# A two-layer graph network on one core: the first layer's experts finish their rows in the slots and scatter them to token order

## The chip, the cores and the metric

One Trainium2 chip, one core. The metric is the device time of one execution in microseconds, as the median of several runs. All matrix products are in fp32.

## The reference

```python
# N = 3125 rows of D = 256, 50000 edges (src, dst); a layer adds to x twice
xn = layernorm(x)
x = x + gnn0(xn, src, dst) + mix0(xn)
x = x + ffn0(layernorm(x))            # 32 experts of width 64, top 1
xn = layernorm(x)
x = x + gnn1(xn, edge_index) + mix1(xn)
x = x + ffn1(layernorm(x))            # 8 experts of width 1024, top 1

def ffn0(xf):                          # the part that is changed
    idx = argmax(xf @ router_w.T + router_b)
    h = relu(xf @ W1[idx] + b1[idx])
    return relu(h @ W2[idx] + b2[idx])

def gnn1(x):                           # the part that reads its result
    deg = 1 + number of edges into each row
    dinv = 1 / sqrt(deg)
    agg = segment_sum(x[src] * dinv[src], dst) + x * dinv
    return (agg * dinv) @ W.T + b
```

## The kernel before

The rows of x lie in SBUF in the tile X: 128 partitions by 25 row tiles (5 chunks of 5 tiles) of 256 values, with four more columns in each row for the inverse deviation (C_RS), the scaled mean (C_NM), a probability (C_PRB) and the row's number plus one (C_ID). The kernel is written by hand, engine by engine, with semaphores; the order on each engine is the order of the code.

**Edges.** In each layer GpSimd gathers the source rows of the 50,000 edges from a DRAM table, 128 rows with one indirect DMA (L504, function `fetch`), 392 of them in 49 groups of 8, into a ring of 7 groups. TensorE multiplies each group with a one-hot matrix that VectorE writes (`segment`, L1388 and L926), and VectorE adds the product to the aggregate (L930). Of 73 such pairs of group and target window each has 16 recorded matmuls. In the second layer 35 segments lie between the phases of the attention, in a fixed order; the last one takes the rest. A group's place in the ring is freed by its last product (`freed`), and GpSimd waits for that before it fetches seven groups on.

**Experts of the first layer.** The router (L1504, `routed_rows`, `logits`) works through 5 chunks; ScalarE normalizes the rows into XN (L740) and copies them to the tile acc as well (L744). VectorE gives each row a slot in 56 blocks of 128 slots, and GpSimd scatters the normalized rows from acc into the DRAM array slots0 (L529, 25 indirect DMAs). Then 7 turns of 8 blocks follow, each turn in two halves of 4 blocks: SyncE loads slot rows and each block's expert (L392, L395), TensorE transposes the rows (L1522), ScalarE copies them (L765), TensorE makes the hidden values (L1528), ScalarE applies the relu (L769), TensorE makes the output (L1534), VectorE applies the relu while it copies it to SBUF (L1229), and SyncE stores it to the DRAM array yslots (L400). TensorE starts a turn when VectorE has read the last one's output, as both use the same PSUM banks.

**Between the layers.** When the last output is stored, GpSimd gathers all rows from yslots back into token order (L536, 25 indirect DMAs). VectorE, chunk by chunk (`whole_rows`), adds them to X (L852), takes mean and variance (L827, L830), and multiplies the scales with dinv (L857, L858); ScalarE takes the root (L566) and writes the scaled rows into acc (L662), where they are also the start value of the aggregate; SyncE stores them as the second layer's table (L371); and GpSimd starts the gathers of the second layer when that has landed.

```python
def store(q):
    for h in range(2):
        held("e_y_written", q * 2 + (h + 2))
        sp.dma_start(yslots[...], y0[h]...).then_inc(e_put[h], 16)
```

Of the kernel before, what the change touches and what calls it, by code (L numbers as in the profile page):

```python
# [44 lines left out]
STAIL = CAP - (ST - 1) * P  # L45
MT = F1 // P
# [40 lines left out]
def build(nc, a, out):  # L87
    ctx = ExitStack()
    with ctx:
# [8 lines left out]
        table = [dr("table0", [NP, D]), dr("table1", [NP, D])]  # L98
        slots = [dr("slots0", [NB0 * P, D]), dr("slots1", [XB1, XW])]
        yslots = dr("yslots0", [NB0 * P, D])  # L100
# [32 lines left out]
        prb = X[:, :, C_PRB]  # L133
        sd = sb("sd", [P, CT])
        deg = sb("deg", [P, NT])
        rdeg = sb("rdeg", [P, NT])
        dinv = sb("dinv", [P, NT])
# [43 lines left out]
        XALL = acc[:, 0:NT * D].rearrange("p (t f) -> p t f", f=D)  # L181
        a3 = acc[:].rearrange("p (w f) -> p w f", f=AP_)
        ring4 = ring[:].rearrange("p (r j f) -> p r j f", r=R, f=AP_)
        YB = ring[:, 0:NT * D].rearrange("p (t f) -> p t f", f=D)
# [34 lines left out]
        gidx = sb("gidx", [P, NT], I32)  # L219
        ebi = sb("ebi", [1, NB0], I32)  # L220

        half_set = Q0 * (D + EW)
        home = [ring, acc]

        def xb0(p, h):
            return home[p][:, h * half_set:h * half_set + Q0 * D].rearrange("p (s f) -> p s f", s=Q0)

        def wb0(p, h):
            return home[p][:, h * half_set + Q0 * D:(h + 1) * half_set].rearrange("p (s f) -> p s f", s=Q0)

        def flat3(t):
# [3 lines left out]
        y0 = [flat3(Wk)[:, 0:Q0 * D], flat3(tmp)[:, 0:Q0 * D]]  # L235
# [26 lines left out]
            a_messages_final a_xT_stored a_table_stored kv_ready context_in_psum context_in_sbuf mproj_in_psum  # L262
            mproj_written b_xT_loaded b_q_in_psum b_exp_done b_rows_normed b_q_written b_attn_in_psum
            b_sum1_stats b_std1 b_scale1 b_normed1 b_x1_transposed b_x1T_written b_hidden_in_psum b_gelu_done
            b_y_in_psum b_sum2_stats b_std2 b_scale2 b_normed2 b_den_in_psum b_q_scaled b_y_read x_out y_scaled
            deg_ready deg_sd r_rows_normed r_rows_transposed r_xT_written r_logits_in_psum r_logits_read
            r_rows_copied oh_ready ranks_in_psum blocks_named routed logits_exp_done logits_shifted zeroed
            scattered e_rows_transposed e_xT_written e_hidden_in_psum e_hidden_written e_y_in_psum e_y_written
            f_rows_transposed f_xT_written f_hidden_in_psum f_hidden_written f_y_in_psum f_y_written f_y_stored
            out_stored weights1_loaded rows_scaled  # L270
            agg_transposed aggT_written agg_in_psum agg_read wn_in dst_ready valid_placed ring_ones
            x_scales_ready out_placed ids_placed f_normed f_y_scaled f_unfit f_final a_k_in_psum a_k_read a_kv_cleared""".split()
# [3 lines left out]
        e_put = [ctx.enter_context(nc.semaphore(f"e_put{h}")) for h in range(2)]  # L276
# [3 lines left out]
        back = [ctx.enter_context(nc.semaphore(f"back{c}")) for c in range(NC)]  # L280
# [22 lines left out]
        def _(sp):  # L303
# [21 lines left out]
            for L in range(2):  # L325
# [53 lines left out]
                if L == 0:  # L379
# [5 lines left out]

                    sp.wait_ge(S["scattered"], 16 * NT)
                    sp.wait_ge(S["blocks_named"], 1)

                    def load(q, p):

                        for h in range(2):
                            sp.dma_start(xb0(p, h), slots[0][bass.ds(q * (TURN0 * P) + h * (Q0 * P), Q0 * P), :].rearrange("(s p) f -> p s f", p=P)).then_inc(e_in[p][h], 16)  # L392
                            for s in range(Q0):
                                e = sp.value_load(ebi[0:1, bass.ds(q * TURN0 + (h * Q0 + s), 1)], min_val=0, max_val=E0 - 1)
                                sp.dma_start(wb0(p, h)[:, s, :], a["ew"][bass.ds(e, 1), :, :].rearrange("e p f -> p (e f)")).then_inc(e_in[p][h], 16)  # L395

                    def store(q):
                        for h in range(2):
                            held("e_y_written", q * 2 + (h + 2))
                            sp.dma_start(yslots[bass.ds(q * (TURN0 * P) + h * (Q0 * P), Q0 * P), :].rearrange("(s p) f -> p s f", p=P),  # L400
                                         y0[h].rearrange("p (s f) -> p s f", s=Q0)).then_inc(e_put[h], 16)

                    load(0, 0)
                    with sp.Fori(0, NB0 // TURN0 // 2) as i:
                        for p in range(2):
                            q = i * 2 + p

                            held("e_y_in_psum", q * 2 + 1)
                            load(q + 1, 1 - p)
                            store(q)  # L410
                    store(NB0 // TURN0 - 1)
# [31 lines left out]
        def _(gp):  # L443
# [26 lines left out]
            for L in range(2):  # L470
                if L == 0:
                    gp.wait_ge(table_put[0], 48)
                    gp.wait_ge(table_put[1], 32)
                else:
                    gp.wait_ge(S["a_table_stored"], 16 * NC + 16)
# [48 lines left out]
                if L == 0:  # L524
                    gp.wait_ge(S["r_rows_copied"], NC)
                else:
                    gp.wait_ge(S["ids_placed"], 2)
                for t in range(NT):
                    gp.indirect_dma_start(slots[L], bass.IndirectOffsetOnAxis(ap=sidx[:, t:t + 1], axis=0), XALL[:, t, :] if L == 0 else X[:, t, :], None,  # L529
                                          bounds_check=slots[L].shape[0] - 1, oob_is_err=False).then_inc(S["scattered"], 16)  # L530

                if L == 0:
                    for h in range(2):
# [14 lines left out]
        def _(ac):  # L548
            ch = Chain(ac, S["act_chain"], S["idle_a"])

            for n, k in (("a_ktv_added", 1), ("e_y_in_psum", 1), ("e_y_written", 1), ("f_y_written", 1), ("half_used", 2), ("b_self_in_psum", 1), ("b_q_scaled", 1), ("b_y_read", 1),
                         ("added", 1), ("a_xT_stored", 16), ("a_table_stored", 16), ("f_hidden_written", 4), ("r_logits_in_psum", 1), ("r_logits_read", 1)):
                if k:
                    ac.sem_inc(S[n], k)
            for h in range(2):
                ac.sem_inc(e_put[h], 16)
# [16 lines left out]
            for L in range(2):  # L573
                if L == 1:
                    ac.wait_ge(S["deg_ready"], 1)
                    ac.activation(dinv[:], deg[:], ACT.Sqrt, bias=ones[:, 0:1]).then_inc(S["deg_sd"], 1)
                def rows_in(c):
                    held("a_xT_stored", (c + NC * L + 1) * 16)
                    copyT("a_rows_transposed", "a_xT_written", v5(L, c), 2 * B)

# [156 lines left out]
                def routed_rows(c):  # L737
# [4 lines left out]
                    ac.wait_ge(S["r_rows_normed"], v5(L, c))  # L742
                    if L == 0:
                        ac.activation(acc[:, c * CT * D:(c + 1) * CT * D], XN[:].rearrange("p j f -> p (j f)"), ACT.Copy).then_inc(S["r_rows_copied"], 1)  # L744
# [6 lines left out]
                if L == 1:  # L751
                    agg_turned(0)
                root(2 * L + 1, 0)
# [7 lines left out]
                if L == 0:  # L761
                    def turn(q, p):
                        for h in range(2):
                            held("e_rows_transposed", q * 2 + (h + 1))
                            ac.activation(xbT0[h], ps[:, 2 * h * B:2 * h * B + Q0 * D], ACT.Copy).then_inc(S["e_xT_written"], 1)  # L765
                        for h in range(2):
                            held("e_hidden_in_psum", q * 2 + (h + 1))
                            for s in range(Q0):
                                i = ac.activation(h0[0:F0, h, s * P:(s + 1) * P], ps[0:F0, (4 + h) * B + s * P:(4 + h) * B + (s + 1) * P], ACT.Relu, bias=wb0(p, h)[0:F0, s, EW - 1:EW])  # L769
                            i.then_inc(S["e_hidden_written"], 1)  # L770

                    with ac.Fori(0, NB0 // TURN0 // 2) as i2:
                        for p in range(2):
                            turn(i2 * 2 + p, p)
                    turn(NB0 // TURN0 - 1, 0)
# [31 lines left out]
        def _(v):  # L807
# [37 lines left out]
            def whole_rows(L):  # L845

                for c in range(NC):
                    if L == 0:
                        v.wait_ge(x_in[c], 32 if c == NC - 1 else 16)
                    else:  # L850
                        v.wait_ge(back[c], 16 * CT)
                        do(v.tensor_tensor(rows(c), rows(c), YB[:, c * CT:(c + 1) * CT, :], ALU.add))  # L852
# [79 lines left out]
            for L in range(2):  # L932
                nE = (E0, E1)[L]
                if L == 1:
                    v.wait_ge(S["deg_sd"], 1)
                    ch.link(v.reciprocal(dinv[:], dinv[:]))
# [88 lines left out]
                else:  # L1025
                    n0 = v.snap(v.value_load(bi_row[0:1, NG - 1:NG], min_val=NG, max_val=MAXN))
# [132 lines left out]
                whole(1)  # L1159
                for c in range(NC):  # L1160
                    if c + 2 < NC:
                        whole(c + 2)
                    logits(c)
# [36 lines left out]
                if L == 0:  # L1200
                    ch.link(v.tensor_copy(gidx[:], rank))
# [21 lines left out]
                if L == 0:  # L1223
                    def turn(q):
                        for h in range(2):
                            v.wait_ge(e_put[h], (q + 1) * 16)
                            v.sem_inc(S["idle_v"], 1)
# [405 lines left out]
```

## Time and profile before

| | us |
|---|---|
| median of 3 runs | 1824.89 |
| lowest and highest run | 1824.72, 1827.17 |
| profiled execution, its own time | 1825.91 |
| its span on the core | 1824.2 |

The span is the time from the first to the last instruction that the profiler shows; the execution's own time lies 1.7 us over it. Busy shares: PE 73%, PEld 58%, DVE 41%, ACT 21%, POOL 51%.

```profile
PE   4777888889888756078147787777899782499994
POOL 2137777777777710500557777777777302201101
```

Each digit is the busy share of one of 40 equal slices in tenths. The two long runs of sevens on POOL are the gathers of the two layers; between them lie the router, the scatter to the slots (a 5), the experts (0 0) and the gather back (5 5).

### The profile page before, as it was taken

What the parts mean: (1) busy time and instruction counts of PE and PEld (TensorE: products, weight loads), DVE (VectorE), ACT (ScalarE), POOL (GpSimd) and SP (SyncE); (2) the same over time, 40 slices, a digit from 0 to 9 for tenths busy, and PEclk for the clock granted to TensorE, in tenths of its full rate; (3) what the DMA queues carried; (4) which work ended last, traced back from release to release, by engine and by line L of the source; (5) the groups of instructions that cost most, each with busy time, mean ns of one, the idle gap of its engine ahead of it and who ended that gap; (6) DMA issues with size and microseconds to landing.
All of it is one profiled execution on the core that took longest, in us unless ns stands there. A gap on an engine that the chain in (4) does not pass through costs nothing.

```text
span 1824.2 us, 22488 instructions
## 1 busy us (share of the span) xinstructions
PE 1338.6 (73%) x5630; PEld 1051.0 (58%) x5631; DVE 750.1 (41%) x1712; ACT 376.9 (21%) x591; POOL 923.8 (51%) x922
## 2 busy tenths in 40 slices
PE   4777888889888756078147787777899782499994
PEld 3656666667666645077125565655678572267663
DVE  7974455454443356111422123555554242031322
ACT  3422222222100023023232211000000041233421
POOL 2137777777777710500557777777777302201101
PEclk8989899999898865578568998888999985699997
DMA  8523333333343300288433434333333203332310
GB/s 307 214 70 112 95 114 107 99 112 98 97 129 101 104 21 1 97 247 268 128 120 117 131 118 133 112 114 115 100 100 98 55 0 133 134 113 91 133 56 22
DMA packets 103887, 205.99 MB, mean 113 GB/s; under 512 B 18560, under 2 KB 66127, under 8 KB 102812
## 3 DMA queue, kind: packets, MB, share of 16 engines
q0 software_dynamic: 42768, 115.15, 21.8%
q1 hardware_dynamic: 61068, 90.26, 14.7%
q8 instruction: 19, 0.31, 0.1%
q14 instruction: 32, 0.26, 0.0%
HBM read 161.04 MB, written 45.86 MB: 113 GB/s over the span
## 4 chain that ended last, share of the span: by engine, by line
PE 42%; POOL 21%; DVE 12%; issue 12%; ACT 4%; DMA 3%; DVEq 2%; SPq 2%; POOLq 1%; ACTq 0%
POOL ring L504 18%; PE ps L1388 11%; PE ps L1571 6%; PE ps L1561 6%; PE ps L1370 3%; PE ps L1277 2%; POOL slots L529 2%; DVE Wk L995 2%; PE ps L1504 2%; DVE m L992 2%; PE ps L1303 2%; PE ps L1271 1%; POOL ring L536 1%; PE ps L1484 1%; PE ps L1528 1%
## 5 line engine op out<-in xcount | busy, mean ns | idle before, releaser
L504 POOL DMA_INDIRECT ring<-table,src x784 | 793.4, 1012 | 252.0 <-issue 247.4
L1388 PE MATMUL ps<-ring,oh 128*128 x2336 | 585.9, 412 | 128.8 <-DVE oh L926 85.9
L1388 PEld LDWEIGHTS ps<-ring,oh 128*128 128x128 f32 x2336 | 477.1, 208 | 232.2 <-issue 152.5
L926 DVE TENSOR_TENSOR oh<-iota,dst 128x512 f32 x292 | 197.9, 692 | 440.4 <-PE ps L1388 344.3
L543 POOL DMA_INDIRECT out_dram<-Wk,oidx x32 | 31.5, 985 | 218.4 <-DVEq L1256 211.1
L1571 PE MATMUL ps<-ring,acc 128*128 128x256 f32 (+1 forms) x512 | 112.6, 381 | 0.8 <-ACT acc L798 0.8
L1561 PE MATMUL ps<-xT,ring 128*128 128x489 f32 x256 | 108.3, 582 | 1.1 <-issue 1.1
L1571 PEld LDWEIGHTS ps<-ring,acc 128*128 128x128 f32 (+1 forms) x512 | 94.3, 185 | 17.4 <-ACT acc L798 1.5
L1271 PE MATMUL ps<-ident,XN 128*128 128x128 f32 x200 | 35.9, 346 | 90.8 <-ACT XN L589 59.1
L1238 DVE TENSOR_TENSOR Wk<-ps,lng 128x768 f32<-128x768 f32 x8 | 7.7, 958 | 212.3 <-PE ps L1571 212.3
L536 POOL DMA_INDIRECT ring<-yslots,gidx x25 | 25.9, 1036 | 120.4 <-DMA yslots<-TE 113.1
L1271 PEld LDWEIGHTS ps<-ident,XN 128*128 128x128 f32 x200 | 32.1, 187 | 91.8 <-issue 66.6
L1561 PEld LDWEIGHTS ps<-xT,ring 128*128 128x128 f32 x256 | 49.4, 194 | 55.8 <-issue 55.3
L529 POOL DMA_INDIRECT slots<-X,sidx x25 | 24.6, 986 | 104.4 <-DVEq L1222 97.1
L529 POOL DMA_INDIRECT slots<-acc,sidx x25 | 25.6, 1024 | 95.7 <-DVEq L1205 88.3
L798 ACT ACTIVATE acc<-ps,b 128x489 f32<-128x489 f32 x64 | 42.8, 669 | 140.7 <-PE ps L1561 140.5
L1470 PE MATMUL ps<-wm,Kb 128*128 128x256 f32 x100 | 32.0, 493 | 44.5 <-DVE Kb L1090 44.5
L930 DVE TENSOR_TENSOR acc<-acc,ps x146 | 60.8, 417 | 0.0
L1522 PE MATMUL ps<-ident,ring 128*128 128x128 f32 x64 | 12.9, 369 | 64.5 <-DMA ring<-ew_dram 59.2
L1229 DVE TENSOR_SCALAR Wk<-ps 128x1024 f32<-128x1024 f32 x7 | 8.6, 1225 | 116.8 <-PE ps L1534 116.8
L1470 PEld LDWEIGHTS ps<-wm,Kb 128*128 128x128 f32 x100 | 25.3, 259 | 51.3 <-issue 46.4
L1522 PEld LDWEIGHTS ps<-ident,ring 128*128 128x128 f32 x64 | 10.4, 193 | 67.2 <-issue 67.2
(290 smaller groups left out, 1735.8 us busy)
## 6 DMA issues: line engine op xcount, KB each, us to landing
ring<-w_dram SPq DMA_DIRECT2D x16, 1024.0 KB, 7.2
ring<-table,src POOLq DMA_INDIRECT x784
slots<-acc SPq DMA_DIRECT2D x4, 1792.0 KB, 8.2
xT<-xnT_d SPq DMA_DIRECT2D x10, 640.0 KB, 4.6
ring<-ew_dram SPq DMA_DIRECT2D x32, 192.5 KB, 2.8
acc<-ew_dram SPq DMA_DIRECT2D x24, 192.5 KB, 2.9
xnT_d<-xT SPq DMA_DIRECT2D x7, 640.0 KB, 3.8
slots<-acc SPq DMA_DIRECT2D x4, 1040.0 KB, 10.7
```

Source lines behind the costliest of these rows:

```text
L504: gp.indirect_dma_start(ring4[:, g % R, j, 0:D], None, table[L], bass.IndirectOffsetOnAxis(ap=src[:, t:t + 1], axis=0)).then_inc(slot_in[g ...
L529: gp.indirect_dma_start(slots[L], bass.IndirectOffsetOnAxis(ap=sidx[:, t:t + 1], axis=0), XALL[:, t, :] if L == 0 else X[:, t, :], None, b ...
L536: gp.indirect_dma_start(YB[:, t, :], None, yslots, bass.IndirectOffsetOnAxis(ap=gidx[:, t:t + 1], axis=0)).then_inc(back[t // CT], 16)
L798: ac.activation(h1[:, m, :], ps[:, (2 + m % 4) * B:(2 + m % 4) * B + CAP], ACT.Relu, bias=b11[:, e * MT + m:e * MT + m + 1]).then_inc(S["f ...
L926: v.tensor_tensor(oh[:, GH * h:GH * (h + 1), :], iota[:, bass.ds(w128, P)].unsqueeze(1).to_broadcast([P, GH, P]), dst[:, bass.ds(g4 + GH * ...
L930: v.tensor_tensor(r, r, ps[:, bass.ds(((n + n0 + 1) % 2) * B + 6 * B, AP_)], ALU.add).then_inc(S["added"], 1)
L1271: i = tp(ps[:, at + k * CN + j * P:at + k * CN + (j + 1) * P], srcb[:, j, k * P:(k + 1) * P], ident[:])
L1370: i = mm(ps[:, m * CN + a0:m * CN + a1], stationary(q, m), moving(q)[:, a0:a1], start=q == k(m)[0], stop=q == k(m)[-1])
L1388: i = mm(ps[:, bass.ds(((n + n0) % 2) * B + 6 * B, AP_)], oh[:, j, :], ring[:, bass.ds((g % R) * (GT * AP_) + j * AP_, AP_)], start=j == 0 ...
L1470: i = mm(o_, QT[:, q * CN + j * P:q * CN + (j + 1) * P], Mx[:, q, :], start=q == 0, stop=q == 1)
L1561: i = mm(ps[:, (2 + m % 4) * B:(2 + m % 4) * B + CAP], w11[:, s, k, m * P:(m + 1) * P], xb1T[:, k, 0:CAP], start=k == 0, stop=k == KD - 1)
L1571: i = mm(o_, h1[:, m, t * P:t * P + rws], w21[:, s, m, :], start=m == 0, stop=m == MT - 1)
```

## The change

The scatter into slots0 now takes the raw rows of X with their four columns (260 values), so a slot knows its row's value, scales, dinv (kept in C_PRB now) and number. The normalization for the expert is made again from the slot (`slot_rows`, on ScalarE). When a half's output is in PSUM, VectorE (`grown`) adds its relu to the slot's raw row, which gives the new x, takes its statistics, and (`sent`, after ScalarE's root in `slot_root`) writes the second layer's table row beside it, 512 values in all. GpSimd scatters these rows of 2 KB from the buffer both0 to the DRAM array both in token order, 4 indirect DMAs for a half, 56 in all; slots without a row have a number out of bounds. yslots, the gather back, the addition, and the store of the table are gone. The second layer's gathers read the table half of both (the edge list is doubled for that, once, on GpSimd), and SyncE loads the new x from the other half into X. The loops of the turns are written out. The slots' raw rows have three homes in turn, the experts' weights two.

```diff
                 else:
+                    for h in range(2):
+                        sp.wait_ge(e_sent[h], 16 * Q0 * TURNS)
                     for c in range(NC):
-                        sp.wait_ge(S["rows_scaled"], c + 1)
-                        sp.dma_start(table[1][c * CN:(c + 1) * CN, :].rearrange("(j p) f -> p j f", p=P), a3[:, c * CT:(c + 1) * CT, 0:D]).then_inc(S["a_table_stored"], 16)
+                        n = CT - 1 if c == NC - 1 else CT
+                        sp.dma_start(X[:, c * CT:c * CT + n, 0:D], both[c * CN:c * CN + n * P, D:2 * D].rearrange("(j p) f -> p j f", p=P)).then_inc(x_in[c], 16)
...
+                    for q in range(TURNS - 2):
+                        sp.wait_ge(S["e_rows"], 2 * q)
+                        load_rows(q + 2)
+                        sp.wait_ge(S["e_y_in_psum"], 2 * q + 3)
+                        load_experts(q + 2)
...
                 if L == 0:
-                    for h in range(2):
-                        gp.wait_ge(e_put[h], 16 * (NB0 // TURN0) + 16)
-                    for t in range(NT):
-                        gp.indirect_dma_start(YB[:, t, :], None, yslots, bass.IndirectOffsetOnAxis(ap=gidx[:, t:t + 1], axis=0)).then_inc(back[t // CT], 16)
+                    gp.tensor_tensor(src[:], src[:], src[:], ALU.add).then_inc(S["src_doubled"], 1)
+                    for u in range(2 * TURNS):
+                        h = u % 2
+                        gp.wait_ge(S["e_rows"], u + 1)
+                        for k in range(Q0):
+                            gp.indirect_dma_start(both, bass.IndirectOffsetOnAxis(ap=eidx[:, h, k:k + 1], axis=0), both0[h][:, k, :], None,
+                                                  bounds_check=N - 1, oob_is_err=False).then_inc(e_sent[h], 16)
...
-                    ac.wait_ge(S["r_rows_normed"], v5(L, c))
-                    if L == 0:
-                        ac.activation(acc[:, c * CT * D:(c + 1) * CT * D], XN[:].rearrange("p j f -> p (j f)"), ACT.Copy).then_inc(S["r_rows_copied"], 1)
...
+                    def slot_root(u):
+                        ac.wait_ge(S["e_stat"], u + 1)
+                        ac.activation(sc0[:, u % 2, 0, :], mv0[:, u % 2, :, 1], ACT.Sqrt, bias=eps[:]).then_inc(S["e_sd"], 1)
...
+                    for q in range(TURNS):
                         for h in range(2):
-                            held("e_rows_transposed", q * 2 + (h + 1))
+                            ac.wait_ge(S["e_rows_transposed"], q * 2 + (h + 1))
                             ac.activation(xbT0[h], ps[:, 2 * h * B:2 * h * B + Q0 * D], ACT.Copy).then_inc(S["e_xT_written"], 1)
                         for h in range(2):
...
+                            if q:
+                                slot_root(2 * q - 2 + h)
+                            ac.wait_ge(S["e_hidden_in_psum"], q * 2 + (h + 1))
...
                 else:
+                    v.wait_ge(S["rows_scaled"], NC)
                     n0 = v.snap(v.value_load(bi_row[0:1, NG - 1:NG], min_val=NG, max_val=MAXN))
...
                 if L == 0:
...
+                    def grown(u):
+                        q, h = u // 2, u % 2
+                        if q:
+                            v.wait_ge(e_sent[h], 16 * Q0 * q)
+                        v.wait_ge(S["e_y_in_psum"], u + 2)
+                        y = ps[:, (6, 0)[h] * B:(6, 0)[h] * B + Q0 * D].rearrange("p (s f) -> p s f", f=D)
+                        do(v.scalar_tensor_tensor(both0[h][:, :, D:2 * D], y, 0.0, xb0(q, h)[:, :, 0:D], ALU.max, ALU.add))
+                        v.sem_inc(S["e_y_written"], 1)
+                        for k in range(Q0):
+                            i = v.bn_stats(st0[:, h, k, :], both0[h][:, k, D:2 * D])
+                        do(i)
+                        for k in range(Q0):
+                            i = v.bn_aggr(mv0[:, h, k, :], st0[:, h, k, :])
+                        i.then_inc(S["e_stat"], 1)
...
+                    def sent(u):
...
+                        v.wait_ge(S["e_sd"], u + 1)
+                        do(v.reciprocal(sc0[:, h, 1, :], sc0[:, h, 0, :]))
+                        do(v.tensor_tensor(sc0[:, h, 1, :], sc0[:, h, 1, :], b[:, :, C_PRB], ALU.mult))
...
+                        for k in range(Q0):
+                            i = v.tensor_scalar(both0[h][:, k, 0:D], both0[h][:, k, D:2 * D], sc0[:, h, 1, k:k + 1], sc0[:, h, 2, k:k + 1], ALU.mult, ALU.add)
+                        i.then_inc(S["e_rows"], 1)
+
+                    for u in range(2 * TURNS):
+                        grown(u)
+                        if u:
+                            sent(u - 1)
+                    sent(2 * TURNS - 1)
```

On VectorE, in the loop of the turns, the program before reads (e_put counts the stores to yslots; the two L1229 rows stand in a loop of 7 trips):

```order
L1211 TENSOR_SCALAR ebi<-ring 1x56 [waits dve_chain]
L1231 UNCONDITIONAL_BRANCH [waits dve_chain]
L1231 ISA
L815 ISA [waits e_put0]
L1229 TENSOR_SCALAR Wk<-ps 128x1024 [waits e_y_in_psum]
L815 REGISTER_ALU [waits e_put1]
L1229 TENSOR_SCALAR TE<-ps 128x1024 [waits e_y_in_psum]
```

and the changed one, from the second turn's first half on (L1250 to L1256 are `grown`, L1262 to L1269 `sent`; e_sent0 and e_sent1 count the landed scatters of first and second halves):

```order
L1250 SCALAR_TENSOR_TENSOR ring<-ps,ring 128x4x256 [waits e_y_in_psum,e_sent0]
L1253 BN_STATS st<-ring 128x6 [waits dve_chain]
L1253 BN_STATS st<-ring 128x6 x3
L1256 BN_AGGR mv<-st 128x2 [waits dve_chain]
L1256 BN_AGGR mv<-st 128x2 x3
L1262 TENSOR_SCALAR eid<-ring 128x4
L1264 RECIPROCAL sc<-sc 128x4 [waits e_sd]
L1265 TENSOR_TENSOR sc<-sc,ring 128x4 [waits dve_chain]
L1266 SCALAR_TENSOR_TENSOR sc<-mv,sc 128x4 [waits dve_chain]
L1267 SCALAR_TENSOR_TENSOR eidx<-ring,eid 128x4
L1269 TENSOR_SCALAR ring<-ring,sc 128x256 [waits dve_chain]
L1269 TENSOR_SCALAR ring<-ring,sc 128x256 x3
```

One operation for each half has become 18, and the first of them waits for a scatter where it waited for a store.

On GpSimd, from the scatter to the slots to the second layer's first gathers, the program before reads

```order
L529 DMA slots<-acc,sidx 7168x256 x24
L536 DMA ring<-yslots,gidx 128x256 [waits e_put1,e_put0]
L536 DMA ring<-yslots,gidx 128x256 x24
L479 TENSOR_LOAD bi_row [waits a_table_stored]
L479 ISA x2
L504 DMA ring<-table,src 128x256 x16
```

and the changed one (the first two rows of 14 equal pairs stand here; then the last pair and what follows)

```order
L540 DMA slots<-X,sidx 7168x260 x24
L544 TENSOR_TENSOR src<-src 128x392
L549 DMA both<-ring,eidx 3125x512 [waits e_rows]
L549 DMA both<-ring,eidx 3125x512 x3
L493 TENSOR_LOAD bi_row [waits src_doubled,e_sent1,e_sent0]
L493 ISA x2
L518 DMA ring<-both,src 128x256 x16
```

The 25 gathers back are gone, 56 scatters stand in the turns, and the gathers of the second layer wait for the last scatters alone.

## Rows read from the trace of the kernel before

**Rows 1.** The page, the chain that ended last, by engine.

```profile
PE 42%; POOL 21%; DVE 12%; issue 12%; ACT 4%; DMA 3%; DVEq 2%; SPq 2%; POOLq 1%; ACTq 0%
```

**Rows 2.** Windows, experts, between the layers, second layer's gathers: busy us, PE clock, DMA.

```profile
core 0: us, PE busy (x) PEld busy (x) DVE busy (x) ACT busy (x) POOL busy (x), PEclk, DMA share, GB/s
...
768.40:879.30 110.90, 82.25 (x448) 72.79 (x448) 17.64 (x16) 30.22 (x71) 0.00 (x0) 0.76 0.76 232
...
879.30:927.70 48.40, 0.49 (x3) 0.52 (x4) 23.88 (x79) 18.27 (x37) 25.90 (x25) 0.50 0.44 136
927.70:1437.00 509.30, 404.35 (x1611) 310.81 (x1609) 209.99 (x281) 52.63 (x74) 389.48 (x392) 0.89 0.39 114
```

**Rows 3.** Chain of waits in the router, one chunk of five: start, us, what.

```profile
692.49 1.25 ACT xT L571
693.77 4.48 PE ps L1504 x20
```

**Rows 4.** Timeline of the experts, turns 1 and 2, then the last output.

```profile
792.83 1.23 DVE L1229 TENSOR_SCALAR TE<-ps 128x1024 f32<-128x1024 f32 x1 [0.50 <-PE ps L1534]
...
794.36 3.60 PE L1522 MATMUL ps<-ident,acc 128*128 128x128 f32 x16 [1.67 <-DVE TE L1229]
...
798.08 1.02 ACT L765 ACTIVATE Kb<-ps 128x1024 f32<-128x1024 f32 x1 [0.68 <-PE ps L1522]
...
803.67 1.23 DVE L1229 TENSOR_SCALAR Wk<-ps 128x1024 f32<-128x1024 f32 x1 [9.62 <-PE ps L1534]
...
809.07 1.94 PE L1522 MATMUL ps<-ident,ring 128*128 128x128 f32 x8 [0.98 <-DMA ring<-ew_dram]
...
875.03 1.22 DVE L1229 TENSOR_SCALAR TE<-ps 128x1024 f32<-128x1024 f32 x1 [0.50 <-PE ps L1534]
```

**Rows 5.** Second layer's experts: timeline of one handoff from VectorE; line L543 alone.

```profile
1635.18 1.14 DVE L1244 TENSOR_SCALAR Wk<-Wk,Kb 128x256 f32<-128x256 f32 x4
...
1640.61 1.22 DVE L1255 TENSOR_TENSOR Wk<-Wk,Kb 128x1024 f32<-128x1024 f32 x1
...
1642.69 1.01 POOL L543 DMA_INDIRECT out_dram<-Wk,oidx  x1 [23.02 <-DVEq L1256]
...
L543 POOL DMA_INDIRECT out_dram<-Wk,oidx x32: 977/983/1007, 1614.8 to 1814.3; - x32
...
  issue: 7.3, 24
...
DMA to landing us min/median/max: 2.1/2.4/3.5
```

**Rows 6.** Between the layers: timeline, and the table's store from the chain of waits.

```profile
889.57 1.73 DVE L827 BATCH_NORM_STATS2 st<-X 128x6 f32<-128x256 f32 x5
...
892.86 0.16 DVE L858 TENSOR_TENSOR nm<-X,dinv 128x5 f32<-128x5 f32 x1
...
920.34 0.16 DVE L858 TENSOR_TENSOR nm<-X,dinv 128x5 f32<-128x5 f32 x1
920.53 2.56 ACT L662 ACTIVATE acc<-X,nm,rs 128x256 f32<-128x256 f32 x5 [0.85 <-DVE nm L858]
...
923.12 3.32 DMA table<-acc
...
925.25 1.29 DVE L926 TENSOR_TENSOR oh<-iota,dst 128x512 f32 x2 [3.15 <-issue]
...
927.21 2.37 PE L1271 MATMUL ps<-ident,XN 128*128 128x128 f32 x10 [52.33 <-ACT XN L589]
927.72 0.94 POOL L504 DMA_INDIRECT ring<-table,src  x1 [14.38 <-issue]
...
939.90 6.04 PE L1388 MATMUL ps<-ring,oh 128*128 x16 [10.32 <-POOLq L513]
```

**Rows 7.** Second layer's gathers: a wait in total, and two rows of the timeline.

```profile
POOL ring L504 <- issue: 132.9, 390, 14.4
...
1340.69 0.41 DVE L930 TENSOR_TENSOR acc<-acc,ps  x1
...
1342.14 0.95 POOL L504 DMA_INDIRECT ring<-table,src  x1 [0.30 <-issue]
```

More of the change, by code:

```diff
@@ L97, in build @@
         xnT_d = dr("xnT_d", [P, KD, NP])
-        table = [dr("table0", [NP, D]), dr("table1", [NP, D])]
-        slots = [dr("slots0", [NB0 * P, D]), dr("slots1", [XB1, XW])]
-        yslots = dr("yslots0", [NB0 * P, D])
+        table0 = dr("table0", [NP, D])
+        both = dr("both", [N, 2 * D])
+        table = [table0, both.rearrange("n (a f) -> (n a) f", a=2)]
+        slots = [dr("slots0", [NB0 * P, XW]), dr("slots1", [XB1, XW])]
         X = sb("X", [P, NT, XW])
@@ L133, in build @@
         prb = X[:, :, C_PRB]
+        dinv = X[:, :, C_PRB]
         sd = sb("sd", [P, CT])
@@ L136, in build @@
         rdeg = sb("rdeg", [P, NT])
-        dinv = sb("dinv", [P, NT])
+        sdeg = sb("sdeg", [P, NT])
         wn = sb("wn", [P, KD, D])
@@ L397, in store @@
[L397 to L410, printed above, removed]
@@ L411, in _, with load_rows, load_experts @@
-                    store(NB0 // TURN0 - 1)
+                    def load_rows(q):
+                        for h in range(2):
+                            sp.dma_start(xb0(q, h), slots[0][q * (TURN0 * P) + h * (Q0 * P):q * (TURN0 * P) + (h + 1) * (Q0 * P), :].rearrange("(s p) f -> p s f", p=P)).then_inc(ex_in[q % 3][h], 16)
+                    def load_experts(q):
+                        for h in range(2):
+                            for s in range(Q0):
+                                b = q * TURN0 + h * Q0 + s
+                                e = sp.value_load(ebi[0:1, b:b + 1], min_val=0, max_val=E0 - 1)
+                                sp.dma_start(wb0(q % 2, h)[:, s, :], a["ew"][bass.ds(e, 1), :, :].rearrange("e p f -> p (e f)")).then_inc(e_in[q % 2][h], 16)
@@ L474, in _ @@
                 else:
-                    gp.wait_ge(S["a_table_stored"], 16 * NC + 16)
+                    for h in range(2):
+                        gp.wait_ge(e_sent[h], 16 * Q0 * TURNS)
+                    gp.wait_ge(S["src_doubled"], 1)
                 if L == 1:
@@ L772, in _ @@
[L772 to L775, printed above, removed]
+                            if q:
+                                slot_root(2 * q - 2 + h)
+                            ac.wait_ge(S["e_hidden_in_psum"], q * 2 + (h + 1))
+                            for k in range(Q0):
+                                i = ac.activation(h0[0:F0, h, k * P:(k + 1) * P], ps[0:F0, (4 + h) * B + k * P:(4 + h) * B + (k + 1) * P], ACT.Relu, bias=wb0(q % 2, h)[0:F0, k, EW - 1:EW])
@@ L776, in _ @@
+                            i.then_inc(S["e_hidden_written"], 1)
+                        if q + 1 < TURNS:
+                            for h in range(2):
+                                slot_rows(q + 1, h)
+                    for h in range(2):
+                        slot_root(2 * TURNS - 2 + h)
                 else:
@@ L847, in whole_rows @@
                 for c in range(NC):
[L848 to L852, printed above, removed]
+                    v.wait_ge(x_in[c], (L + 1) * (32 if c == NC - 1 else 16))
                     spread(c)
@@ L1159, in _ @@
                 whole(1)
+                if L == 0:
+                    v.wait_ge(S["deg_sd"], 1)
+                    v.wait_ge(S["ids_placed"], 2)
+                    do(v.reciprocal(dinv, sdeg[:]))
                 for c in range(NC):
@@ L1513, in _ @@
                 if L == 0:
[L1514 removed]
+                    for q in range(TURNS):
+                        p = q % 2
                         for h in range(2):
                             if h == 0:
[L1517 to L1520 removed]
+                                pe.wait_ge(S["e_y_written"], q * 2 + 1)
+                            pe.wait_ge(S["e_normed"], q * 2 + (h + 1))
+                            for k2 in range(Q0):
@@ L1536, in turn @@
+                            for k2 in range(Q0):
+                                i = mm(ps[:, (6, 0)[h] * B + k2 * D:(6, 0)[h] * B + (k2 + 1) * D], h0[0:F0 + 1, h, k2 * P:(k2 + 1) * P],
+                                       wb0(p, h)[0:F0 + 1, k2, KD * F0:KD * F0 + D], start=True, stop=True)
                             i.then_inc(S["e_y_in_psum"], 1)
-                    per = 16 * (Q0 + 1)
-                    with pe.Fori(0, NB0 // TURN0 // 2) as i2:
-                        for p in range(2):
-                            turn(i2 * 2 + p, p, (i2 + 1) * per)
```

125 lines of the change are left out of this document (59 added, 66 removed).

## The prediction

> **What bounds the kernel now.** I read the page first: PE holds the largest share of the chain that ended last, POOL the next [rows 1]. That says that no engine bounds the whole, so I cut the time by stage with the view of windows [rows 2]. Three stretches matter. The experts take 110.9 us, with POOL idle and PE busy for 82.25 us; one turn takes (875.03 - 792.83) / 6 = 13.7 us, from one last output to the next [rows 4]. Between the layers lie 48.4 us in which PE does nothing: 25 gathers back, the chunks on VectorE, the store of the table. Then 392 gathers fill 509.3 us, 1.30 us each, and POOL is busy for 389.48 us of it. GpSimd's own pace sets that stage: of its 132.9 us of idle time, 14.4 lie before the first gather and the other 118.5 are 389 gaps of 0.30 us, so it never waits for a free place [rows 7]. But it comes close: the gather at 1342.14 us, the first of its group, needs the place of a group whose product VectorE adds at 1340.69 us, 1.5 us earlier. So two things must be early for the second layer to end early: GpSimd's first gather (now 927.72 us) and TensorE's first product with an edge group (now 939.90 us) [rows 6]. To move one alone helps only until the ring's slack of about 2 us is used.
>
> **The change, part by part.**
>
> *Router.* Five copies of normalized rows leave ScalarE. Its chunk is bound by TensorE's logits of 4.48 us, which follow the copy of xT at once [rows 3], so I count 0. The root and the reciprocal for dinv come in here, on ScalarE and VectorE, under the same matmuls: 0, at most 0.7 us if uncovered. The scatter to the slots carries 260 values for 256: 0. The doubling of the edge list runs on GpSimd while SyncE loads the first turn: 0.
>
> *First turn.* SyncE issues the two row loads ahead of the experts; the last expert lands as before. ScalarE's eight normalizations are done by then. The last output of turn 0 was read at 794.1 us [rows 4]; the transposes are now ahead of the expert's landing, which gains some 5 us, and `grown` for the first half gives back 1.8 us of statistics. I take 792 us for the end of the second half's addition.
>
> *The following six turns.* Here a new wait decides. VectorE runs grown(u), sent(u-1), grown(u+1), and grown(u+1) waits until scatter u-1 has landed, as it writes the same buffer. sent(u-1) stands directly ahead of it. So nothing of one half's scatter is hidden: each half costs VectorE's work plus GpSimd's issue plus landing, in series. The prices:
> - handoff from VectorE to GpSimd: 1642.69 - (1640.61 + 1.22) = 0.86 us [rows 5];
> - four scatters: three steps of 0.98 + 0.30 us, 3.9 us, and 2.4 us from the last issue to landing [rows 5], with 0.1 us for the wake-up 7.2 us in all with the handoff;
> - the addition from PSUM, 128x1024: 1.23 us as the relu copy [rows 4], 1.3 with its wait;
> - four statistics, 4/5 of 1.73 us, and four small aggregations, in all 1.8 us [rows 6];
> - `sent`: five operations on 4 values at 0.16 us [rows 6] with waits, 0.9 us, and four of 128x256 at 1.14 us together [rows 5]: 2.0 us, 2.1 with the wake-up.
>
> Take t as the end of the addition of a turn's second half. TensorE starts the next turn 0.3 us later; from its first transpose to the end of the second copy it takes 799.10 - 794.36 = 4.7 us [rows 4]. ScalarE makes the root of sent(2q-2) only behind those copies, so that root is there at t + 5.4. sent to 7.5, scatter landed and seen at 14.7. The first half's output would be in PSUM 9.3 us behind the first transpose (803.67 - 794.36), or about 13 where TensorE stays at its low clock (8 transposes 1.94 us [rows 4]), so the scatter ends last. Then grown(2q) 3.1, sent(2q-1) 2.1, its scatter 7.2, and the addition 1.3: t + 28.4. **A turn takes 28.4 us for 13.7**, and TensorE, SyncE and the DMA queues have room in it. Six turns end at 792 + 170 = 962 us.
>
> *Tail.* Statistics 1.8, sent(12) 2.0, handoff 0.9, eight scatters of 1.28 us with seven steps 9.0 (sent(13) is hidden behind the first four), landing 2.4: the last row has landed at 978 us, where the outputs before were read by 876.3.
>
> *Between the layers.* The gathers back, the additions and the table's store are gone. GpSimd's first gather came 1.3 us behind the table's landing at 926.4 [rows 6], so it comes at 979.5, **52 us later** than before. But X must be loaded again: SyncE's issue and landing take about 4.5 us (a chunk of the table 3.32 [rows 6], the first of five), then five chunks of 3.45 us on VectorE (889.57 to 893.02), the scaled rows 2.6: 24.4 us. From there the old spacing holds: 925.25 is 2.1 us behind the scaled rows' 923.1, and now the value load and the memset, which ran beside ScalarE's work, come behind it too, about 2.6 us more; the transposes of the normalized rows, 4.1 us behind them as at 927.21, last 2.4 us. TensorE's first edge product so comes 31 us behind the last landing, at 1009, **69 us later** than 939.9.
>
> *Second layer.* GpSimd now leads TensorE by 17 us more than before, and the ring's slack is about 2. It therefore has to wait for places in the attention phases, and the end moves with TensorE: 69 - 2 = 67 us. All behind the gathers is unchanged.
>
> *Sum.* 1825.9 + 67 = 1893 us against the profiled execution's own time; the median is 1.0 us lower, the same within the resolution: a measurement of this kernel tells about 0.2%, 3.7 us. **Forecast 1893 us.**
>
> *The price that no row shows* is that of a scatter with rows of 2 KB. Rows of 1040 and 1024 bytes both cost 0.98 us to issue; from below I take that, and it is the nearest row. From above I double it, if issue goes by bytes, and add 1 us of landing: a half then costs 4.9 us more in series, some 55 us in the end.
>
> *A rule against the change.* The four operations of 128x256 took 0.29 us each, and VectorE now runs 56 such beside a GpSimd that issues scatters. The Trainium skill (SBUF — State Buffer, Who interferes with whom) says that VectorE in a two-port mode, which such an operation can enter, locks GpSimd out of writing descriptors until it ends. By that rule the sum would grow by at most 1.2 us: the series above keeps the two engines apart, save for sent(13).
>
> **The rivals.**
> 1. *The ring takes up TensorE's lateness.* Then GpSimd's start alone counts: +52, 1878 us. For it: GpSimd doesn't wait now, and TensorE catches up at the end. Against: the 1.5 us at 1342. A cheap scatter of empty slots (7168 slots hold 3125 rows) would come out near the same; against it, all 32 scatters of the second layer, partly empty ones too, lie between 0.98 and 1.01 us. Chance 0.17.
> 2. *Rows of 2 KB cost twice:* 1948 us. For it: no row shows one. Against: cost goes by rows in all rows seen. Chance 0.10.
> 3. *Faster: the loop keeps its pace.* If the wait in `grown` finds the scatter landed (each half's work overlaps the other's, as two buffers are for), a turn stays at 13.7 us: last landing at 792 + 82 + 16 = 890, TensorE's first product at 921, 19 us earlier, 1805 us. It decides at a turn of 17 us, where TensorE's start is not moved. For it: the buffers alternate, TensorE has 82.25 / 7 = 11.8 us of work in a turn, and VectorE by the prices above 2 x 5.1 = 10.2. Against: the order of the rows on VectorE, in which sent(u-1) and the wait on its scatter are neighbours. Chance 0.05.
> 4. *No difference,* a turn of about 17 us by chance: 0.02.
>
> **How the numbers follow.** My series has 0.66. The range: each half's sum may be 0.3 us off either way by wake-ups and landing (2.1 to 3.5 us), 14 times, and TensorE's clock moves a turn by 0.7 us; with rival 1 that gives 1870 below. Above, a part of rival 2 and waits that I don't see, 1928. Faster 0.05, same 0.02, slower 0.93, from the same cases.
>
> **What would show it.** In the profile after: VectorE's L1250 released by DMA on `both` rather than by PE; turns of 28 us with PE busy for under half, its granted clock at the lower level for much of the loop; 56 scatters of 0.98 us; first gather near 980 us; first edge product some 30 us behind the last landing; and POOL waiting some 15 us for PE in the second layer. A turn under 17 us would prove the main step wrong; a first edge product at 970 or earlier would prove the size wrong; scatters of 2 us would mean rival 2.

## The result and the profile after

The changed kernel takes 1894.93 us (median of 4, 1894.03 to 1895.57), the one before, in the same comparison, 1824.81 us. The ratio is 1.039, with a 95% interval of 1.0374 to 1.0407: **slower by 70 us**. The profiled execution took 1894.43 us, its span is 1892.7 us against 1824.2.

Windows of the kernel after, for the experts, the start of the second layer, and its gathers (columns as in [rows 2]):

```profile
768.00:978.00 210.00, 81.07 (x448) 71.74 (x448) 69.81 (x253) 60.53 (x140) 54.91 (x56) 0.67 0.37 119
978.00:1010.00 32.00, 2.05 (x10) 1.99 (x10) 15.87 (x74) 17.82 (x37) 22.57 (x24) 0.50 0.62 192
980.00:1506.00 526.00, 403.78 (x1612) 309.82 (x1612) 226.13 (x355) 70.49 (x111) 392.57 (x392) 0.88 0.40 116
```

The experts' stage has grown from 110.9 to 210 us, with about the same work of TensorE in it, 81 us. From its end to TensorE's first edge product it takes 33 us (978 to 1011.15) where it took 60.6 (879.30 to 939.90). Every engine is idle for more than half of the experts' stage, so the question is what they wait for. The waits in that stretch (engine, line, who ended it: us in total, times, the longest):

```profile
POOL both L549 <- DVE ring L1269: 126.8, 11, 29.8
DVE ring L1250 <- DMA both<-ring,eidx: 94.4, 12, 9.7
PE ps L1566 <- DVEq L1251: 92.7, 6, 19.2
DVE sc L1264 <- ACT sc L778: 17.4, 6, 3.1
```

The addition L1250 stands 14 times in the program, and 12 times it waited for the landing of a scatter, every time but the two in the first turn. TensorE waits for that addition in turn, 6 times. The timeline of one turn shows the circle that these waits make (lines left out are marked):

```profile
786.61 1.19 DVE L1250 SCALAR_TENSOR_TENSOR ring<-ps,ring 128x1024 f32<-128x1024 f32 x1
787.92 3.19 PE L1566 MATMUL ps<-ident,ring 128*128 128x128 f32 x16 [2.72 <-DVEq L1251]
...
792.07 0.29 ACT L778 ACTIVATE sc<-mv,eps 128x4 f32<-128x4 f32 x1
...
793.07 1.38 DVE L1269 TENSOR_SCALAR ring<-ring,sc 128x256 f32<-128x256 f32 x4
...
795.24 0.99 POOL L549 DMA_INDIRECT both<-ring,eidx  x1 [29.83 <-DVE ring L1269]
...
799.11 0.98 POOL L549 DMA_INDIRECT both<-ring,eidx  x1 [0.30 <-issue]
801.73 1.22 DVE L1250 SCALAR_TENSOR_TENSOR ring<-ps,ring 128x1024 f32<-128x1024 f32 x1 [7.27 <-DMA both<-ring,eidx]
...
805.56 1.38 DVE L1269 TENSOR_SCALAR ring<-ring,sc 128x256 f32<-128x256 f32 x4
806.96 0.93 SPq L404 DMA_DIRECT2D ring<-slots  x2
...
808.65 9.04 SPq L411 DMA_DIRECT2D acc<-ew_dram  x8
...
811.57 0.98 POOL L549 DMA_INDIRECT both<-ring,eidx  x1 [0.31 <-issue]
816.63 1.22 DVE L1250 SCALAR_TENSOR_TENSOR ring<-ps,ring 128x1024 f32<-128x1024 f32 x1 [9.69 <-DMA both<-ring,eidx]
817.96 3.68 PE L1566 MATMUL ps<-ident,ring 128*128 128x128 f32 x16 [19.17 <-DVEq L1251]
```

Read it from one addition to the next: rows written (L1269), 0.8 us to GpSimd, four issues, landing, addition. VectorE does nothing in that time, 7.3 us from 794.45 to 801.73. The second landing is the long one: 5.1 us from the last issue at 811.57 to the addition at 816.63, against 2.6 us for the first half (799.11 to 801.73). While the second half's scatters are issued and land, SyncE issues ten loads from 806.96 us on, which its wait on e_rows releases at the same moment as these scatters.

The start of the second layer, in the timeline:

```profile
976.74 0.98 POOL L549 DMA_INDIRECT both<-ring,eidx  x1 [0.30 <-issue]
...
978.86 4.30 SPq L386 DMA_DIRECT2D X<-both  x5
980.42 1.00 POOL L518 DMA_INDIRECT ring<-both,src  x1 [2.71 <-issue]
...
983.36 1.73 DVE L849 BATCH_NORM_STATS2 st<-X 128x6 f32<-128x256 f32 x5 [14.26 <-DMA X<-both]
...
1001.27 2.56 ACT L667 ACTIVATE acc<-X,nm,rs 128x256 f32<-128x256 f32 x5 [0.85 <-DVE nm L876]
...
1004.79 0.91 DVE L1045 MEMSET ps<- 128x1024 f32 x1 [3.55 <-ACT acc L667]
...
1008.59 1.29 DVE L944 TENSOR_TENSOR oh<-iota,dst 128x512 f32 x2 [2.89 <-issue]
...
1011.15 6.69 PE L1432 MATMUL ps<-ring,oh 128*128 x16 [0.83 <-issue]
```

GpSimd begins 1.6 us behind the last landing (980.42), TensorE's first edge product comes 30.7 us behind that, where it was 12.2 us [rows 6]. And in the gathers that follow, GpSimd now waits for places in its ring, which it did not before [rows 7]; the waits of that stretch:

```profile
POOL ring L518 <- PE ps L1432: 14.3, 9, 5.5
```

### The profile page after: what moved, and what is told of

Read it like the earlier page. It is cut to its first block and busy times, and to the rows that moved or that the text cites. A ratio compares the mean times of both kernels' runs of the same rounds, so it can differ in the third digit from the quotient of the medians.

```text
span 1892.7 us, 22596 instructions
## 1 busy us (share of the span) xinstructions
PE 1339.3 (71%) x5630; PEld 1050.2 (55%) x5631; DVE 794.4 (42%) x1944; ACT 400.9 (21%) x656; POOL 955.4 (50%) x954
## 5 line engine op out<-in xcount | busy, mean ns | idle before, releaser
L518 POOL DMA_INDIRECT ring<-table,src x392 | 402.7, 1027 | 118.6 <-issue 115.5
L518 POOL DMA_INDIRECT ring<-both,src x392 | 392.6, 1001 | 134.4 <-issue 119.8
L540 POOL DMA_INDIRECT slots<-X,sidx x50 | 50.2, 1005 | 199.9 <-DVEq L1242 97.1
L549 POOL DMA_INDIRECT both<-ring,eidx x56 | 54.9, 981 | 157.4 <-DVE ring L1269 126.8
L1566 PE MATMUL ps<-ident,ring 128*128 128x128 f32 x112 | 25.0, 414 | 144.2 <-DVEq L1251 92.7
L1566 PEld LDWEIGHTS ps<-ident,ring 128*128 128x128 f32 x112 | 22.1, 220 | 147.5 <-DVEq L1251 95.1
L948 DVE TENSOR_TENSOR acc<-acc,ps x146 | 60.6, 415 | 0.0
L1250 DVE SCALAR_TENSOR_TENSOR ring<-ps,ring 128x1024 f32<-128x1024 f32 x10 | 12.2, 1221 | 111.3 <-DMA both<-ring,eidx 64.0
```

Of the source, the lines that this page charges most:

```text
L518: gp.indirect_dma_start(ring4[:, g % R, j, 0:D], None, table[L], bass.IndirectOffsetOnAxis(ap=src[:, t:t + 1], axis=0)).then_inc(slot_in[g ...
L549: gp.indirect_dma_start(both, bass.IndirectOffsetOnAxis(ap=eidx[:, h, k:k + 1], axis=0), both0[h][:, k, :], None, bounds_check=N - 1, oob_ ...
L948: v.tensor_tensor(r, r, ps[:, bass.ds(((n + n0 + 1) % 2) * B + 6 * B, AP_)], ALU.add).then_inc(S["added"], 1)
L1566: i = tp(ps[:, 2 * h * B + k2 * D + k * P:2 * h * B + k2 * D + (k + 1) * P], xn0[h][:, k2, k * P:(k + 1) * P], ident[:])
```

## The experiments

All are edits of the changed kernel and compute the whole reference. Times are medians, each compared with the kernel before on the same chip. That kernel took 1824.81 us beside the changed one, 1822.05 beside e1 to e4, 1822.01 beside e5 to e8 and 1821.37 beside e9, so times from different groups are to be compared to within some 3 us. The other columns are from the one profiled execution of each. A turn is the sixth part of the time from the first to the last addition of a second half; "to the end" is from the first edge product of the second layer to the end of the span.

| kernel | us | ratio to before (95%) | turn | last scatter issued | first gather | first edge product | to the end |
|---|---|---|---|---|---|---|---|
| before | 1824.81 | | 13.7 | | 927.72 | 939.90 | 884.3 |
| changed | 1894.93 | 1.039 (1.0374 to 1.0407) | 29.1 | 976.74 | 980.42 | 1011.15 | 881.6 |
| e1 | 1886.33 | 1.035 (1.0329 to 1.0371) | 27.7 | 966.22 | 969.91 | 1000.62 | 883.7 |
| e2 | 1838.14 | 1.0085 (1.0063 to 1.0107) | 19.6 | 919.99 | 923.68 | 954.02 | 881.7 |
| e3 | 1816.83 | 0.9972 (0.9959 to 0.9986) | 16.4 | 899.29 | 902.98 | 933.31 | 880.8 |
| e4 | 1810.10 | 0.9936 (0.9916 to 0.9956) | 15.1 | 890.47 | 894.15 | 924.55 | 881.6 |
| e5 | 1896.11 | 1.0407 (1.0389 to 1.0425) | 29.4 | 979.37 | 995.17 | 1013.74 | 883.5 |
| e6 | 1907.00 | 1.0466 (1.0447 to 1.0486) | 29.3 | 979.83 | 983.51 | 1025.48 | 880.2 |
| e7 | 1805.15 | 0.9914 (0.9897 to 0.9932) | 14.7 | 888.08 | 891.76 | 922.06 | 881.0 |
| e8 | 1808.26 | 0.9928 (0.9909 to 0.9946) | 15.2 | 890.46 | 894.14 | 922.90 | 883.4 |
| e9 | 1806.83 | 0.9919 (0.9905 to 0.9933) | 14.5 | 887.77 | 891.46 | 920.32 | 880.7 |

**e1, SyncE's loads later.**

```diff
-                        sp.wait_ge(S["e_rows"], 2 * q)
+                        if q:
+                            sp.wait_ge(e_sent[1], 16 * Q0 * q)
                         load_rows(q + 2)
```

> Only SyncE's wait is moved: it loads the rows and experts of turn q+2 when the scatters of turn q-1 have landed, not already when their rows are written. In the changed kernel the second half's scatter lands some 5 us after its last issue, the first half's 2.6. Theory (those scatters share the DMA queues with SyncE's ten loads, issued at the same moment): both land in about 2.6 us, a turn takes 26.7 us for 29.1, the kernel 1881 us for 1895. Rival (rows of 2 KB land slowly in themselves): the 5 us stay, 1895 us.

The timeline of e1, last issue of a second half and what follows it:

```profile
810.02 0.98 POOL L550 DMA_INDIRECT both<-ring,eidx  x1 [0.30 <-issue]
812.59 0.93 SPq L404 DMA_DIRECT2D ring<-slots  x2
812.59 1.22 DVE L1251 SCALAR_TENSOR_TENSOR ring<-ps,ring 128x1024 f32<-128x1024 f32 x1 [7.20 <-DMA both<-ring,eidx]
```

The landing is 2.6 us where it was 5.1: the loads were what made it long, and rows of 2 KB land about as fast as rows of 1 KB (2.4 us in the median [rows 5]). The kernel gains 8.6 us, not 14. The expectation took six turns to be disturbed, but only four turns of the changed kernel have loads beside their scatters (the last two have none). In these four the second half's wait is 2.2 to 2.5 us shorter, 9.1 us in sum, close to what was gained.

**e2, VectorE's order, with the two buffers.** `grown` is cut into its addition (`put`) and its statistics (`spread0`).

```diff
-                    for u in range(2 * TURNS):
-                        grown(u)
-                        if u:
-                            sent(u - 1)
-                    sent(2 * TURNS - 1)
+                    for q in range(TURNS):
+                        put(2 * q)
+                        put(2 * q + 1)
+                        for h in range(2):
+                            spread0(2 * q + h)
+                            sent(2 * q + h)
```

ScalarE's roots move with it (that of a first half to the end of its turn):

```diff
-                            if q:
-                                slot_root(2 * q - 2 + h)
+                            if q and not h:
+                                slot_root(2 * q - 1)
...
-                    for h in range(2):
-                        slot_root(2 * TURNS - 2 + h)
+                        slot_root(2 * q)
+                    slot_root(2 * TURNS - 1)
```

> VectorE's order alone is changed: both additions of a turn first, then statistics and rows of the first half, then of the second; ScalarE's roots move with them. Two buffers as before. Theory (the order put a half's scatter in series with the next half's addition): the first scatter starts some 5 us after the additions and both lie under TensorE's next turn, only the second one's landing is still waited for; a turn takes about 19 us for 29.1, the kernel 1834 us. Rival (scatter and landing are the bound in themselves, whatever the order): a turn stays over 26 us, the kernel over 1875.

A turn takes 19.6 us, and the kernel 1838 us for 1834 expected. The same operations, bytes and buffers in another order save 57 us. So it was not the scatters' price but their place.

**e3, a third buffer, with the order as changed.**

```diff
-        both0 = [... for h in range(2)]
+        both0 = [... for h in range(2)] + [TE[:, 0:Q0 * 2 * D].rearrange("p (s f) -> p s f", s=Q0)]
...
-                            v.wait_ge(e_sent[h], 16 * Q0 * q)
+                            v.wait_ge(e_sent[n], 16 * Q0 * (u // 3))
```

Here n is u % 3. The statistics, scales and numbers come in three sets too, and the third buffer lies in the memory of TE, which this stage leaves idle.

> A third buffer for the finished rows, VectorE's order as in the changed kernel. The wait on the scatter just issued goes; the one before that is waited for. Theory: a turn takes about 17.5 us, bound by the root behind the next turn's copies and by VectorE, the kernel about 1825 us. Rival (as above): over 1875.

A turn takes 16.4 us, and of e3's additions one alone still waited for a scatter, for 0.2 us. The kernel takes 0.3% less than the one before, and 8 us less than expected. This and all later gains over the kernel before are under 1%, too small to be called faster where 2% is the measure.

**e4, both:** the edit is the sum of the two diffs above.

> Both: the new order and the third buffer. Theory: no scatter is waited for, TensorE's turn of 9.6 to 12 us and two additions set the pace, about 14.5 us a turn as in the kernel before (13.7); last landing at 893, first edge product 32 us later at 925 for 939.9 before, the kernel 1807 us, faster than both. Rival (GpSimd's 8 scatters of 1.29 us and their landing hold the pace): 17 us and more a turn, 1822 or over.

The timeline of e4, the additions of two turns:

```profile
794.77 1.22 DVE L1250 SCALAR_TENSOR_TENSOR TE<-ps,ring 128x1024 f32<-128x1024 f32 x1 [1.00 <-PE ps L1583]
...
800.03 1.22 DVE L1250 SCALAR_TENSOR_TENSOR ring<-ps,ring 128x1024 f32<-128x1024 f32 x1 [4.03 <-DMA both<-ring,eidx]
...
860.45 1.23 DVE L1250 SCALAR_TENSOR_TENSOR ring<-ps,acc 128x1024 f32<-128x1024 f32 x1 [1.59 <-PE ps L1583]
862.17 1.23 DVE L1250 SCALAR_TENSOR_TENSOR TE<-ps,acc 128x1024 f32<-128x1024 f32 x1 [0.50 <-PE ps L1583]
```

15.1 us a turn and 0.64% under the kernel before. The expectation that no scatter is waited for missed: in four of the turns the second addition still waited some 4 us for a scatter of three halves ago; in the last two, which have no loads beside them, it waited for TensorE, or for 0.55 us.

**e5 and e6, ten microseconds on one engine.** e5 puts 12 memsets of an unused tile on GpSimd ahead of the second layer's first gather, e6 puts 11 on VectorE ahead of the first one-hot matrix.

```diff
                     gp.wait_ge(S["src_doubled"], 1)
+                    for i in range(12):
+                        gp.memset(junk[:], 0.0).then_inc(S["pad"], 1)
+                        gp.wait_ge(S["pad"], i + 1)
```

```diff
                     v.wait_ge(S["rows_scaled"], NC)
+                    for i in range(11):
+                        v.memset(junk[:], 0.0).then_inc(S["pad"], 1)
+                        v.wait_ge(S["pad"], i + 1)
```

> The changed kernel with some 10.4 us more work on GpSimd (12 memsets of an unused tile) between the last landing and the second layer's first gather. Theory (TensorE's late start sets the end, the ring takes up GpSimd's): GpSimd waited 14.3 us for places in the ring and now waits for about 4; the kernel stays at 1895 us, at most 1897. Rival (GpSimd's start counts): 1905 us.

> The changed kernel with some 10.2 us more work on VectorE (11 memsets of an unused tile) between the scaled rows and the first one-hot matrix, which TensorE's first edge product needs. Theory: GpSimd's wait for places grows by 10 us to some 24, the kernel takes 1905 us. Rival (GpSimd's start counts): 1895 us.

From the last scatter's issue to the first gather e5 takes 15.8 us for 3.7, which is 12.1 us more; the kernel stays at 1896.1 us. From the last scatter to the first edge product e6 takes 45.7 us for 34.4, 11.3 us more; the kernel takes 1907.0, 12 us more. (The interval of e5's ratio overlaps that of the changed kernel, that of e6's lies above it.) The waits of GpSimd for TensorE in the second layer, of e5 and then of e6:

```profile
POOL ring L522 <- PE ps L1436: 5.1, 7, 2.2
```

```profile
POOL ring L519 <- PE ps L1436: 26.6, 10, 9.2
```

14.3 us of waiting in the changed kernel become 5.1 and 26.6: the ring takes up GpSimd's lateness, and hands TensorE's on in full.

**e7, e4 with SyncE's later loads.**

```diff
-                        sp.wait_ge(S["e_rows"], 2 * q)
+                        if q:
+                            sp.wait_ge(e_sent[(2 * q - 1) % 3], 16 * Q0 * ((2 * q - 1) // 3 + 1))
```

> The third buffer, the new order of VectorE and the later loads of SyncE together. Theory: without SyncE's loads beside them the scatters land in 2.6 us, the waits of 4 us in four of the turns go, a turn takes 13.8 us for 15.1, the kernel 1802 us for 1810. Rival (the loads, started later, come too late for their turn and collide with the next scatters): a turn takes 15 us or more, 1810 us or over.

1805.15 us, a turn of 14.7 us for 15.1; its interval overlaps that of e4, its first edge product comes 2.5 us earlier (922.06). The loads, started later, now stand beside other scatters (ten from 817.75 us on, and scatters from 820.05 to 830.06): second additions still waited for 2.4 to 3.2 us in five turns. The trace shows 0.4 us a turn where 1.3 were expected.

**e8, e4 with two moves at the start of the second layer.**

```diff
-                    ac.activation(warm[:, 2:3], eps[:], ACT.Exp)
                     normed_rows(0)
+                    ac.activation(warm[:, 2:3], eps[:], ACT.Exp)
...
-                    v.wait_ge(S["rows_scaled"], NC)
                     n0 = v.snap(...)
...
                 v.wait_ge(S["pairs_listed"], -(-MAXN // 512) + 2 + L)
+                if L == 1:
+                    v.wait_ge(S["rows_scaled"], NC)
```

> The third buffer and the new order of VectorE, and two moves at the start of the second layer: ScalarE normalizes the first chunk ahead of its table load, VectorE clears PSUM ahead of its wait for the scaled rows. Theory: TensorE's first edge product comes some 2 us nearer to the last landing, 28 us for 30.4, and the end with it, 1808 us for 1810. Rival (another wait takes its place): the same 30 us.

From the first gather to the first edge product it takes 28.8 us for e4's 30.4; the total can't tell it from e4.

**e9, all of it:** the edits of e4, e7 and e8 together.

> All four edits together: third buffer, VectorE's new order, SyncE's later loads, and the two moves at the start of the second layer. From the first edge product to the end of the span took 880 to 884 us in all runs so far. The later loads alone brought the first edge product from 924.6 to 922.1 us, the start moves alone to 922.9. Theory (the two add up): 920 us, a span of 1802 us, the kernel about 1803 us. Rival (one hides the other): 922 us, 1805 us.

The first edge product comes at 920.32 us and the span is 1801.0, as the sum of the two said, but the profiled execution was the fastest of six. The median is 1806.8 us for 1803 expected and can't be told from e7's: what the last two edits add is less than such a comparison resolves.

## Why the prediction held, and which of its terms missed

**The main step held.** The wait on the scatter ended last at all 12 additions behind the first turn. e2 takes the scatter and the wait for it apart by order, e3 by a third buffer, and they give back 57 and 78 us. The rival in which the loop keeps its pace was priced at 1805 us; e7, whose turn takes 14.7 us, runs in 1805.15. That the two agree so closely is luck: the rival's turn was 13.7 us, its first turn's end nearly 7 us later than e7's (792 for 785.3), and its own numbers (19 us off 1825.9) give 1807. But a time near it is within the design, and the order in which it was written, with two buffers, kept it from it.

**Its terms**, against the trace after:
- First turn: its second addition ended at 787.8 us for 792 forecast. Of these 4.2 us, 2.4 are no effect of the turn: SyncE's first load of slot rows came at 765.97 us for 768.37 before, and in the variants, which are alike up to there, it lies between 764.3 and 768.4. From that load to the end of the second addition it took 21.8 us for 25.7 before, 1.8 us less than the forecast's terms say. What these 1.8 us are was not tested apart.
- A turn: 29.1 us for 28.4. The mean is close because errors of both signs meet in it. The first half's stretch from the end of one addition to the start of the next, 13.8 to 14.4 us, was put at 14.7. The second half's was put at 11.1; it took 13.4 to 13.7 in four turns (13.7 from 802.95 to 816.63) and 10.7 in the last two. What failed there is the landing: 2.4 us was taken from a stage in which two loads of slot rows are issued beside the scatters (1641.92 and 1642.33 us), and beside ten loads the second halves of four turns took 4.8 to 5.1. Those four turns took 30.2 us each, the last two, with no loads beside them, 27.0. e1 puts 2.2 to 2.5 us of that down to the loads. The rest goes along with a landing of 2.1 to 2.2 us for 2.6; the last scatters have fewer rows to write or none, but no run tests that apart. The four operations of 128x256 took 1.38 us for 1.14.
- TensorE's low clock was expected for much of the loop. The mean granted clock was 0.67 of full speed, between the two levels of 1.2 and 2.4 GHz, against 0.76 before. It was not quite free: the 16 transposes of a turn took 3.19 us at a granted clock of 0.59 (787.92) and 3.68 us at 0.50 (817.96), and the root that `sent` waits for stands behind them, so the wait for the root grew from 2.6 to 3.1 us in four turns. The forecast's 4.7 us for transposes and copies, read at a clock of 0.54, had this in it. What came later in TensorE's turn cost nothing, as the scatter ended last.
- Tail: last landing at about 978.8 for 978; first gather 980.42 for 979.5.
- Start of the second layer: first edge product at 1011.15 for 1009, that is 71 us later than before for 69.
- Ring: 14.3 us of waiting for some 15. 71.3 us of lateness became 68.5 of span; the difference of 2.7 us lies within the 880 to 884 us that this stretch takes from run to run, so it neither shows nor refutes the 2 us of slack in the sum.

**The rivals.** That the ring takes up TensorE's lateness is out: e6 shows the opposite. In all ten kernels and the one before 880 to 884 us lie between the first edge product and the end, while from the first gather it is 896.5 (before), 912.3 (changed) and 902.0 (e5). Doubled cost for rows of 2 KB is out too; line L549 of the kernel after:

```profile
L549 POOL DMA_INDIRECT both<-ring,eidx x56: 977/980/990, 795.2 to 976.7; - x56
...
DMA to landing us min/median/max: 2.1/2.6/5.5
```

The 56 scatters cost 0.98 us each, whether a block of slots has rows or none: the four from 795.2 us on moved 0.79 MB in all, the sixteen from 943.6 us on 0.00 MB.

**The rule that speaks against the change** could be watched at one place of the changed kernel, where VectorE writes the last half's rows beside a scatter:

```profile
967.33 1.50 DVE L1269 TENSOR_SCALAR ring<-ring,sc 128x256 f32<-128x256 f32 x4
967.74 0.98 POOL L549 DMA_INDIRECT both<-ring,eidx  x1 [7.38 <-issue]
```

The scatter took its usual 0.98 us, the four operations 1.50 us for 1.38 elsewhere. In e4, where such pairs come in most turns, all 56 scatters lie between 0.977 and 1.024 us. The Trainium skill (SBUF — State Buffer, Who interferes with whom) says that when a VectorE instruction in a two-port mode and GpSimd contend, the one that comes later is blocked until the first ends. Here no scatter was seen blocked, and the cost is 0.1 us on VectorE, under the 1.2 us that the forecast allowed. That is no test of the rule, as no row shows whether these operations ran in such a mode.

## What to carry to other kernels

Two buffers hide a transfer only if the engine that fills them has other work between the step that releases a transfer and the next fill of the same buffer. So write down, for each wait, what the same engine does between the cause and the wait. Where two engines start a stage at different times with a ring between them, find which of the two starts the end follows, before you make the other one earlier: here a gather that started 12 us later cost nothing that could be told from the noise, and a first product 11 us later cost 12. A transfer's landing time taken from a stage with fewer loads beside it may be too short (2.4 us forecast, up to 5.1 here); look for what is released by the same semaphore.

## What the runs showed of the hardware that was not expected

An indirect scatter of 128 rows takes GpSimd 0.98 us with rows of 1024, 1040 and 2048 bytes alike, and as long when no row's number is in bounds and nothing is moved. Its landing, 2.6 us from the last of four issues to the waiting addition, becomes 4.8 to 5.1 us when ten plain loads (2.6 MB) are issued at the same time; with those moved away it is 2.6 us again (e1).
